# Storing the dense sum plainly, adding expert rows in the scatter, and one wait for three in the layernorm

## The chip, the cores and the metric

One Trainium2 chip, one of its cores. The metric is device time in microseconds (us) of that core. The engines are TensorE (PE; its weight loads are shown apart as PEld), VectorE (DVE), ScalarE (ACT), GpSimd (POOL) and SyncE (SP). SP and POOL issue DMA transfers here. In a row of the profile L897 is line 897 of the kernel.

## What is computed

A mixer, an attention and a mixture-of-experts feed-forward, in float32, over 64 sequences of 187 tokens (375 frames, cut to 374 and averaged in pairs), 128 features wide:

```python
h = tok(x)                                  # 4 rounds of tanh(X @ W_in[i] + b), z = |core| X X, tanh(z @ W_out[i] + b); mean; pairs averaged
h = h + attn(layernorm(h))                  # 8 heads: softmax(x Q x^T) x V
n = layernorm(h); logits = n @ gate_w.T     # top-1 of 8 experts, weight softmax over one value = 1
y = (silu(n @ w1[e].T) * (n @ w3[e].T)) @ w2[e].T       # e: the token's expert
y = y + gelu(n @ sw1.T) @ sw2.T             # shared expert, every token
out = h + y
```

## The kernel before

All five engines run programs of their own, tied by semaphores; the order on each engine is the order in which the code calls it.

**Phase 1.** 32 pairs of sequences go through a software pipeline. `iterations` (L96) runs `step(it, par)` on each engine for it = -2 to 33: the first six written out, then a hardware loop (`Fori`, L101) of twelve turns with two iterations each, then the rest written out. In one iteration the engines work on four pairs at once: mixer of pair it+2, layernorm and queries of it+1, scores and softmax of it, second layernorm of it-1, routing of it-2. VectorE's `step` (L828) holds the layernorms (`layernorm`, L720: three `bn_stats`, then three `bn_aggr`), the routing (`choose`, L768, and `place_rows`, L788) and most copies out of PSUM. `place_rows` writes each token's place in its expert's list twice: into `place_i` for the scatter of the normed rows, and into `place_all`, kept for all pairs (L807). `wait_apart` (L87) computes a semaphore's count in a register inside the loop and waits for it.

**Dense stage.** For each pair, PE runs the shared expert (`shared_up`, `shared_down`), ScalarE the gelu, and VectorE's `add_shared` (L820) adds the result to the residual `base`, which SP's `load_base` (L350) brought back from `h2_store`. GpSimd's `scatter_y` (L479) then scatters `base` row by row into `sorted_y`, at the places of `place_all`: three indirect DMAs per pair, 96 in all. Eight more write pad rows.

**Phase 2.** 101 tiles of 128 rows, each of one expert, written out for the first eight and last thirteen and looped in between (`tiles`, L108). SP loads the tile's normed rows with their row numbers (`load_rows`, L358) and its rows of `sorted_y` (`load_y`, L364) four tiles ahead. ACT and DVE copy the expert's two up matrices, PE multiplies (L1239 up, L1251 down), DVE adds `y_base` to the result into `res` (L975, two buffers), and GpSimd casts the row numbers (L563) and scatters `res` into the output (L565). SP's load for tile t+4 waits for the cast of tile t (L360). The first `load_y` waits until every `scatter_y` has landed (L423).

Of the kernel before, what the change touches and what calls it, by code (L numbers as in the profile page):

```python
# [41 lines left out]
D = 128  # L42
# [31 lines left out]
SENT = ((PAIRS, 9), (PAIRS, 11), (PAIRS + 1, 2), (PAIRS + 1, 5))  # L74
# [3 lines left out]
FIRST_ROWS = PAIRS - 6  # L78


def wait(eng, sem, count):
# [40 lines left out]
def has(tile):  # L122
    return not isinstance(tile, int) or 0 <= tile < TILES
# [7 lines left out]
def tower(nc, xT, w_in, b_in, w_out, b_out, core, q_w, v_w, gate_w, w1, w3, w2, sw1, sw2, out):  # L131
    ctx = ExitStack()
    with ctx:  # L133
        def sb(name, shape, dt=F32):
            return ctx.enter_context(nc.sbuf_tensor(name, shape, dt))

        def sem(name):
            return ctx.enter_context(nc.semaphore(name))
# [78 lines left out]
        place_all = sb("place_all", [128, PAIRS * RT], I32)  # L217
# [23 lines left out]
        tile_ids = [sb(f"tile_ids{i}", [128, 1], I32) for i in range(2)]  # L241
# [3 lines left out]
        y_base = [z_flat[i][:, IDW:IDW + D] for i in range(BANKED)]  # L245
        xgT = [xn[:, i, :] for i in range(2)]
        res = [h_raw[:, i, :] for i in range(2)]
# [44 lines left out]
        def probs_T_bank(n):  # L292
# [4 lines left out]
        sorted_y = nc.dram_tensor("sorted_y", (E * CAP + 128, D), F32, kind="Internal").ap()  # L297
# [5 lines left out]
            "filled", "dummy_rows", "dummy_y",  # L303
# [8 lines left out]
            "next_ok", "ids_stepped", "ids_ok", "place_kept", "pad_ok", "padded", "y_padded",  # L312
# [7 lines left out]
        y_scattered = [sem(f"y_scattered{i}") for i in range(BASES)]  # L320
        got_in = [sem(f"got_in{i}") for i in range(BANKED)]
        y_in = [sem(f"y_in{i}") for i in range(BANKED)]
        stored = [sem(f"stored{i}") for i in range(2)]
# [5 lines left out]
        def _(sp):  # L329
# [11 lines left out]
            sp.dma_start(sorted_y[E * CAP:E * CAP + 128, :], pad_row[:, 0:D]).then_inc(s["dummy_y"], 16)  # L341
# [8 lines left out]
            def load_base(k):  # L350

                if k >= BASES:
                    sp.wait_ge(y_scattered[k % BASES], k // BASES * RT * 16)
                sp.wait_ge(s["h2_stored"], (k + 1) * 16)
                sp.dma_start(base[k % BASES], h2_store[k * COLS:(k + 1) * COLS, :].rearrange("(t p) x -> p t x", t=RT))\
                  .then_inc(base_in[k % BASES], 16)

            def load_rows(t, n):  # L358

                place_t = sp.value_load(tab_row[0:1, bass.ds(t, 1)], min_val=0, max_val=E * REGION)  # L360
                sp.dma_start(got[n % BANKED], sorted_rows[bass.ds(place_t * 128, 128), :]).then_inc(got_in[n % BANKED], 16)
                return place_t

            def load_y(place_t, n):  # L364

                sp.dma_start(y_base[n % BANKED], sorted_y[bass.ds(place_t * 128, 128), :]).then_inc(y_in[n % BANKED], 16)
# [38 lines left out]
            for k in range(PAIRS):  # L405
                if 2 <= k < PAIRS - XS:
                    load_xs(k + XS)
                if k < 2 * E:
                    w_sb, w_up = (w1_sb, w1) if k % 2 == 0 else (w3_sb, w3)
                    part = slice(k // 2 * INNER, k // 2 * INNER + INNER)  # L410
                    sp.dma_start(w_sb[:, part], w_up[:, part]).then_inc(s["up_weights"], 16)
                if 2 <= k < PAIRS - 2:
                    load_base(k + 2)
                if k == FIRST_ROWS:
                    sp.wait_ge(s["dummy_rows"], 16)
                    sp.wait_ge(s["dummy_y"], 16)
# [4 lines left out]
                    first = [load_rows(t, t) for t in range(BANKED)]  # L421
# [13 lines left out]
            for par in range(2):  # L435
                sp.wait_ge(stored[par], 16 * ((TILES + 1 - par) // 2))
# [3 lines left out]
        def _(gp):  # L440
# [38 lines left out]
            def scatter_y(k):  # L479

                gp.wait_ge(s["place_kept"], k + 1)
                gp.wait_ge(s["base_ok"], k + 1)
                for t in range(RT):
                    gp.indirect_dma_start(sorted_y,
                                          bass.IndirectOffsetOnAxis(ap=place_all[:, k * RT + t:k * RT + t + 1], axis=0),
                                          base[k % BASES][:, t, :], None, bounds_check=E * CAP - 1,
                                          oob_is_err=False).then_inc(y_scattered[k % BASES], 16)

            def step(it, par):
                a, b, d, e = it + 2, it + 1, it - 1, it - 2  # L490
                for n in range(STEPS):
                    i, m = divmod(n, 3)
                    if isinstance(it, int) and (it, n) in SENT:
                        scatter_y(SENT.index((it, n)))
# [55 lines left out]
            for k in range(len(ADDED), PAIRS):  # L550
                scatter_y(k)
                for at, pads, cols, landed in ((len(ADDED), sorted_rows, IDW, "padded"),
                                               (len(ADDED) + E, sorted_y, D, "y_padded")):
                    if at <= k < at + E:
                        gp.indirect_dma_start(pads, bass.IndirectOffsetOnAxis(ap=pad_place[:, k - at:k - at + 1], axis=0),
                                              pad_row[:, 0:cols], None, bounds_check=E * CAP - 1,
                                              oob_is_err=False).then_inc(s[landed], 16)

            def scatter(t, n, turn):
                wait_apart(gp, got_in[n % BANKED], (turn * (LISTED // BANKED) + n // BANKED + 1) * 16, s["filled"])  # L560
                wait_apart(gp, stored[n % 2], (turn * (LISTED // 2) + n // 2) * 16, s["filled"])
                wait_apart(gp, s["res_ok"], t + 1, s["filled"])
                gp.tensor_copy(tile_ids[n % 2][:, :], got[n % BANKED][:, D:D + 1]).then_inc(s["tile_ids_ok"], 1)  # L563
                wait_apart(gp, s["tile_ids_ok"], t + 1, s["filled"])
                gp.indirect_dma_start(out, bass.IndirectOffsetOnAxis(ap=tile_ids[n % 2][:, :], axis=0),  # L565
                                      res[n % 2][:, :], None, bounds_check=ROWS - 1,
                                      oob_is_err=False).then_inc(stored[n % 2], 16)

            tiles(gp, scatter)
# [119 lines left out]
        def _(dve):  # L689
# [78 lines left out]
            def choose(e):  # L768

                wait_apart(dve, s["logits_ok"], e + 1, s["gp_const"])  # L770
                for t in range(RT):
                    dve.max(top[:, t, :], logits[:, t, :]).then_inc(s["top_ok"], 1)
                for t in range(RT):
                    wait_apart(dve, s["top_ok"], e * RT + t + 1, s["gp_const"])
                    dve.max_index(top_i[:, t, :], top[:, t, :], logits[:, t, :]).then_inc(s["topi_ok"], 1)
# [12 lines left out]
            def place_rows(e, par):  # L788
# [18 lines left out]
                dve.tensor_tensor(place_all[:, bass.ds(e * RT, RT)], place_f[:, :], pad_far[:, :], ALU.add)\  # L807
                   .then_inc(s["place_kept"], 1)
# [159 lines left out]
            def step2(t, n, turn):  # L968
                up_copy(t + 2, n + 2)
                hidden(t + 1, n + 1)  # L970

                wait(dve, stored[n % 2], (turn * (LISTED // 2) + n // 2) * 16)
                wait(dve, s["down_mm"], t + 1)
                wait(dve, y_in[n % BANKED], (turn * (LISTED // BANKED) + n // BANKED + 1) * 16)
                dve.tensor_tensor(res[n % 2][:, :], y_base[n % BANKED], y_ps[n % 2][:, 0:D], ALU.add)\  # L975
                   .then_inc(s["res_ok"], 1)
# [326 lines left out]
```

## Time and profile before

| | |
|---|---|
| three timed runs | 1650.0, 1655.74, 1655.78 us (median 1655.74) |
| profiled execution, its time and span | 1647.52 us, 1645.8 us |
| mean granted TensorE clock in it | 0.983 of full speed |
| busy share of PE, DVE, ACT, POOL | 96%, 63%, 57%, 56% |

Durations in the text come from the profiled execution, whose span runs from the first to the last instruction. Phase 1 lasts until about 1165 us, the dense stage to about 1341 us, phase 2 to the end. The hardware loop of phase 1 lies between about 180 and 1052 us. The profile counts register, branch and semaphore instructions as no busy time, so an engine that fetches or waits looks idle there.

### The profile page before, as it was taken

To read this page: it belongs to the slowest core of one execution; us is meant where nothing else is said; L and a number is where in the kernel's file an instruction comes from. 1 tells how busy PE (TensorE), PEld (TensorE's weight loads), DVE (VectorE), ACT (ScalarE), POOL (GpSimd) and SP (SyncE) were. 2 spreads that over 40 slices of the span, in tenths; PEclk is the share of its full clock that TensorE was granted. 3 is DMA by queue.
4 is the path that set the end of the run, shared out by engine and by line. 5 is a ranking of instruction groups with operands and counts; after the bars stand their busy time and mean duration, and the time that the engine had idled before them with its cause. 6 is when DMAs were issued, how large, how long until landed. Compare 5 with 4: busy or idle time off the path is not lost. (4 is left out here: it accounts for less than half of the span.)

```text
span 1645.8 us, 40525 instructions
## 1 busy us (share of the span) xinstructions
PE 1577.4 (96%) x11485; PEld 1307.8 (79%) x11486; DVE 1039.2 (63%) x2954; ACT 931.5 (57%) x2131; POOL 914.7 (56%) x1199
## 2 busy tenths in 40 slices
PE   6999999999999999999999999999999999999996
PEld 2787877777777787777878777788788789999996
DVE  2567776676767676676767667778530126777774
ACT  4666666565656565566656556665433334555553
POOL 6556666555656565555656555663377643444443
PEclk9999999999999999999999999999999999999998
DMA  3000010010001000000100001001165322222221
GB/s 122 11 28 27 25 35 25 29 33 24 24 24 33 24 27 26 27 31 24 33 25 24 29 24 33 24 24 51 59 199 166 121 71 62 72 72 70 70 70 40
DMA packets 82698, 79.92 MB, mean 49 GB/s; under 512 B 11816, under 2 KB 70828, under 8 KB 82448
## 3 DMA queue, kind: packets, MB, share of 16 engines
q1 hardware_dynamic: 72112, 58.70, 12.0%
q0 software_dynamic: 9888, 19.67, 3.4%
q8 instruction: 36, 0.59, 0.2%
q14 instruction: 86, 0.70, 0.1%
q10 hardware_dynamic: 576, 0.27, 0.1%
HBM read 46.22 MB, written 33.18 MB: 48 GB/s over the span
## 5 line engine op out<-in xcount | busy, mean ns | idle before, releaser
L477 POOL TENSOR_TENSOR sq<-xl 128x374 f32<-128x374 f32 x256 | 206.9, 812 | 279.7 <-ACT xl L590 276.6
L1062 PE MATMUL score_ps<-xnT,wide 128*128 128x187 f32 x1512 | 308.1, 327 | 0.0
L842 DVE TENSOR_REDUCE neg_max<-score_ps 128x2 f32<-128x374 f32 x378 | 205.9, 545 | 151.6 <-PE score_ps L1062 145.2
L1062 PEld LDWEIGHTS score_ps<-xnT,wide 128*128 128x128 f32 x1512 | 249.4, 193 | 38.6 <-issue 0.6
L1001 PE MATMUL side_ps<-sq,w_out_c 128*128 128x374 f32 x496 | 213.4, 513 | 6.0 <-POOL sq L477 5.9
L590 ACT ACTIVATE xl<-side_ps,b_in_sb 128x374 f32<-128x374 f32 x248 | 142.0, 572 | 118.1 <-PE side_ps L1001 116.4
L758 DVE COPY wide<-side_ps 128x384 f32<-128x384 f32 x256 | 142.3, 556 | 105.1 <-PE side_ps L1033 99.6
L529 POOL TENSOR_TENSOR z_sum<-z_sum,z 128x374 f32<-128x374 f32 x192 | 185.3, 977 | 41.8 <-ACT z L590 41.8
L590 ACT ACTIVATE z<-side_ps,b_out_sb 128x374 f32<-128x374 f32 x248 | 142.3, 574 | 112.9 <-PE side_ps L1001 111.8
L625 ACT ACTIVATE wide<-score_ps,neg_max 128x187 f32<-128x187 f32 x378 | 136.3, 415 | 88.0 <-DVE neg_max L842 85.8
L1031 PE MATMUL side_ps<-xnT,q_sb 128*128 128x256 f32 x512 | 155.8, 386 | 2.8 <-DVE wide L758 2.3
L1001 PE MATMUL side_ps<-xl,w_in_sb 128*128 128x374 f32 x372 | 157.6, 505 | 0.3
L625 ACT ACTIVATE prob<-score_ps,neg_max 128x187 f32<-128x187 f32 x378 | 135.9, 413 | 25.9 <-DVE neg_max L842 25.7
L565 POOL DMA_INDIRECT out_rows<-h_raw,tile_ids x101 | 98.5, 975 | 87.7 <-DMA out_rows<-h_raw,tile_ids 59.9
L541 POOL DMA_INDIRECT sorted_rows<-rows,place_i x96 | 98.9, 1030 | 80.4 <-issue 40.6
L1031 PEld LDWEIGHTS side_ps<-xnT,q_sb 128*128 128x128 f32 x512 | 89.6, 190 | 40.3 <-DVE wide L758 8.7
L600 ACT ACTIVATE pT<-bank 128x384 f32<-128x384 f32 x128 | 62.8, 491 | 95.0 <-PE bank L1082 94.8
L1239 PE MATMUL score_ps<-xn,up_w 128*128 128x128 f32 x808 | 108.1, 277 | 3.4 <-DVE up_w L952 3.4
L1033 PEld LDWEIGHTS side_ps<-xnT,q_sb 128*128 128x128 f32 x512 | 97.3, 190 | 13.2
L1239 PE MATMUL bank<-xn,up_w 128*128 128x128 f32 x808 | 107.6, 276 | 0.0
L837 DVE COPY pT<-bank 128x384 f32<-128x384 f32 x128 | 70.6, 551 | 53.7 <-issue 32.2
L1239 PEld LDWEIGHTS score_ps<-xn,up_w 128*128 128x128 f32 x808 | 99.6, 194 | 3.6 <-DVE up_w L952 3.6
(182 smaller groups left out, 3318.0 us busy)
## 6 DMA issues: line engine op xcount, KB each, us to landing
xin<-in_xT SPq DMA_DIRECT2D x32, 374.0 KB, 3.1
z<-sorted_rows SPq DMA_DIRECT2D x101, 66.0 KB, 1.8
z<-sorted_y SPq DMA_DIRECT2D x101, 64.0 KB, 1.9
h_store<-rows SPq DMA_DIRECT2D x32, 192.0 KB, 2.1
xn2T_store<-xn2T SPq DMA_DIRECT2D x32, 192.0 KB, 1.9
sq<-xn2T_store SPq DMA_DIRECT2D x32, 192.0 KB, 2.8
wide<-in_w SPq DMA_DIRECT2D x16, 256.0 KB, 3.8
w_sb<-in_w SPq DMA_DIRECT2D x1, 2048.0 KB, 9.0
```

What stands on the lines that cost most here:

```text
L477: gp.tensor_tensor(sq[i][:, h, :], xl[i][:, h, :], xl[i][:, h, :], ALU.mult).then_inc(s["squared"], 1)
L529: gp.tensor_tensor(z_sum[:, h, :], left[:, h, :], right[:, h, :], ALU.add)\
L541: gp.indirect_dma_start(sorted_rows, bass.IndirectOffsetOnAxis(ap=place_i[par][:, t:t + 1], axis=0), rows[par][:, t, 0:IDW], None, bounds_ ...
L565: gp.indirect_dma_start(out, bass.IndirectOffsetOnAxis(ap=tile_ids[n % 2][:, :], axis=0), res[n % 2][:, :], None, bounds_check=ROWS - 1, o ...
L590: act.activation(dst[:, h, :], mix_bank(a, u)[:, 0:FRAMES], ACT.Tanh, bias=bias[:, i:i + 1])\
L625: e = act.activation(prob[hp % 2][:, row, half * HALF:half * HALF + TOK], scores_in(c, n)[:, t, :], ACT.Exp, bias=neg_max[:, n % 4, t:t + 1])
L758: dve.tensor_copy(qx[p][:, j // 2, :, HALF * (j % 2):HALF * (j % 2) + HALF], src).then_inc(s["qx_ok"], 1)
L842: dve.tensor_reduce(neg_max[:, n % 4, :], scores_in(c, n), AX.X, ALU.max, negate=True)\
L1001: pe.matmul(mix_bank(a, u)[:, 0:FRAMES], w[:, i, :], rhs[:, h, :], start=True, stop=True)\
L1031: pe.matmul(out[:, :, main:main + 128], q_sb[:, j, :], xnT[p][:, :].rearrange("p (t n) -> p t n", t=RT)[:, 0::2, :], start=True, stop=True)
L1062: v = pe.matmul(out[:, t, :], q, xnT[p][:, half * HALF:half * HALF + TOK], start=True, stop=True)
L1239: m = pe.matmul(up_ps[2 * i + n % 2][:, c * 128:c * 128 + 128], up_w[n % SLOTS][:, i, c * 128:c * 128 + 128], xgT[n % 2][:, :], start=True ...
```

## The change

The output itself takes the dense sum: SP stores `base` into the output rows with one plain DMA per pair (`store_base`), and `scatter_y`, `sorted_y`, its pad rows, `place_all` and `load_y` go. In phase 2 DVE only copies the expert result into `res` (four buffers instead of two), and GpSimd's scatter adds it to the output rows in the transfer (`compute_op=ALU.add`), after it has waited once for all stores of `base`. GpSimd casts the row numbers of tile t+1 ahead of tile t's scatter, and SP's load for tile t+4 waits for the cast and for PE's transpose of tile t. In `layernorm` and `choose` one wait for the third count stands in place of three.

```diff
@@ load_base, store_base (SP)
-                    sp.wait_ge(y_scattered[k % BASES], k // BASES * RT * 16)
+                    sp.wait_ge(base_stored[k % BASES], k // BASES * 16)
...
+            def store_base(k):
+                sp.wait_ge(s["base_ok"], k + 1)
+                sp.dma_start(out[k * COLS:(k + 1) * COLS, :].rearrange("(t p) x -> p t x", t=RT), base[k % BASES])\
+                  .then_inc(base_stored[k % BASES], 16)
@@ SP, dense stage and phase 2
+                if k > 0:
+                    store_base(k - 1)
...
-            for slot in y_scattered:
-                sp.wait_ge(slot, 16 * PAIRS // BASES * RT)
-            sp.wait_ge(s["y_padded"], 16 * E)
-            for t in range(BANKED):
-                load_y(first[t], t)
-
+            store_base(PAIRS - 1)
             def more_rows(t, n, turn):
                 if has(t + BANKED):
                     wait(sp, s["tile_ids_ok"], t + 1)
-                    load_y(load_rows(t + BANKED, n), n)
+                    wait(sp, s["x_tr"], t + 1)
+                    load_rows(t + BANKED, n)
@@ GpSimd, phase 2
-            def scatter(t, n, turn):
...
+            def cast_ids(t, n, turn):
+                if has(t):
+                    wait_apart(gp, got_in[n % BANKED], (turn * (LISTED // BANKED) + n // BANKED + 1) * 16, s["filled"])
+                    wait_apart(gp, stored[n % RES], (turn * (LISTED // RES) + n // RES) * 16, s["filled"])
+                    gp.tensor_copy(tile_ids[n % RES][:, :], got[n % BANKED][:, D:D + 1]).then_inc(s["tile_ids_ok"], 1)
+
+            def add_to_out(t, n, turn):
+                wait_apart(gp, s["tile_ids_ok"], t + 1, s["filled"])
+                cast_ids(t + 1, n + 1, turn)
                 wait_apart(gp, s["res_ok"], t + 1, s["filled"])
...
+                gp.indirect_dma_start(out, bass.IndirectOffsetOnAxis(ap=tile_ids[n % RES][:, :], axis=0),
+                                      res[n % RES][:, :], None, bounds_check=ROWS - 1,
+                                      oob_is_err=False, compute_op=ALU.add).then_inc(stored[n % RES], 16)
+
+            cast_ids(0, 0, 0)
+            for slot in base_stored:
+                gp.wait_ge(slot, 16 * PAIRS // BASES)
+            tiles(gp, add_to_out)
@@ VectorE, layernorm (choose alike with top_ok)
+                wait_apart(dve, s[stat], n * RT + RT, s["gp_const"])
                 for t in range(RT):
-                    wait_apart(dve, s[stat], n * RT + t + 1, s["gp_const"])
                     dve.bn_aggr(mv[:, t, :], st[:, t, :]).then_inc(s[mean], 1)
@@ VectorE, place_rows
-                dve.tensor_tensor(place_all[:, bass.ds(e * RT, RT)], place_f[:, :], pad_far[:, :], ALU.add)\
-                   .then_inc(s["place_kept"], 1)
@@ VectorE, phase 2
-                wait(dve, stored[n % 2], (turn * (LISTED // 2) + n // 2) * 16)
+                wait(dve, stored[n % RES], (turn * (LISTED // RES) + n // RES) * 16)
                 wait(dve, s["down_mm"], t + 1)
-                wait(dve, y_in[n % BANKED], (turn * (LISTED // BANKED) + n // BANKED + 1) * 16)
-                dve.tensor_tensor(res[n % RES][:, :], y_base[n % BANKED], y_ps[n % 2][:, 0:D], ALU.add)\
+                dve.tensor_copy(res[n % RES][:, :], y_ps[n % 2][:, 0:D])\
                    .then_inc(s["res_ok"], 1)
```

On VectorE, in the loop of phase 1, the first layernorm before (REGISTER_ALU and ISA are register arithmetic):

```order
L84 REGISTER_ALU
L723 BN_STATS st<-h_raw 128x6 [waits h_out]
L723 BN_STATS st<-h_raw 128x6 x2
L91 ISA
L726 BN_AGGR mv<-st 128x2 [waits stat1,gp_const]
L91 REGISTER_ALU
L726 BN_AGGR mv<-st 128x2 [waits stat1,gp_const]
L91 REGISTER_ALU
L726 BN_AGGR mv<-st 128x2 [waits stat1,gp_const]
```

and the same place now:

```order
L84 REGISTER_ALU
L709 BN_STATS st<-h_raw 128x6 [waits h_out]
L709 BN_STATS st<-h_raw 128x6 x2
L91 ISA
L712 BN_AGGR mv<-st 128x2 [waits stat1,gp_const]
L712 BN_AGGR mv<-st 128x2 x2
```

Two register instructions and two waits are gone, which also take instructions of their own where one instruction can't hold them all. The same happens at the second layernorm and at `choose`. On VectorE in the same loop, the end of `place_rows` before:

```order
L802 TENSOR_REDUCE place_f<-place_of 128x3 [waits placeof_ok]
L84 REGISTER_ALU [waits placef_ok]
L805 TENSOR_TENSOR place_i<-place_f,pad_far 128x3 [waits scattered0]
L807 ISA
L807 TENSOR_TENSOR place_all<-place_f,pad_far 128x3
L84 ISA
L837 COPY pT<-bank 128x2x192 [waits pT_tr]
```

and now:

```order
L788 TENSOR_REDUCE place_f<-place_of 128x3 [waits placeof_ok]
L84 REGISTER_ALU [waits placef_ok]
L791 TENSOR_TENSOR place_i<-place_f,pad_far 128x3 [waits scattered0]
L84 ISA
L821 COPY pT<-bank 128x2x192 [waits pT_tr]
```

In all, the body of VectorE's loop (two iterations) has 259 instructions in the program before and 233 in the changed one, register and semaphore instructions included; ahead of the loop there are two fewer. The loop bodies of ScalarE (198), GpSimd (134) and PE keep their lengths. On GpSimd, in the loop of phase 2, a tile and the start of the next before:

```order
L115 ISA
L91 ISA [waits got_in0,filled]
L91 ISA [waits stored0,filled]
L563 CAST tile_ids<-z 128x1 [waits res_ok,filled]
L565 DMA out_rows<-h_raw,tile_ids 12288x128 [waits tile_ids_ok,filled]
L91 REGISTER_ALU [waits filled,stored1,got_in1]
```

and now:

```order
L115 ISA
L91 ISA [waits tile_ids_ok,filled]
L91 REGISTER_ALU [waits got_in1,filled]
L542 CAST tile_ids<-z 128x1 [waits stored1,filled]
L548 DMA out_rows<-h_raw,tile_ids 12288x128 [waits res_ok,filled]
L91 REGISTER_ALU
```

The cast stands now ahead of the wait for the result (`res_ok`), and is that of the next tile.

## Rows read from the trace of the kernel before

**Rows 1.** The page's busy times: engine, busy us, share of the span, instructions.

```profile
PE 1577.4 (96%) x11485; PEld 1307.8 (79%) x11486; DVE 1039.2 (63%) x2954; ACT 931.5 (57%) x2131; POOL 914.7 (56%) x1199
```

**Rows 2.** Waits of PE: line, releaser, us in total, times, longest.

```profile
PE side_ps L1041 <- DVE wide L758: 28.5, 11, 2.7
...
PE score_ps L1239 <- DVE up_w L952: 3.4, 1, 3.4
```

**Rows 3.** Timeline around one loop turn: start, us, engine, line, [idle before <-releaser].

```profile
323.33 0.55 DVE L895 COPY xn2T<-bank 128x384 f32<-128x384 f32 x1
...
323.83 0.57 ACT L590 ACTIVATE xl<-side_ps,b_in_sb 128x374 f32<-128x374 f32 x1 [0.45 <-PE side_ps L1001]
...
324.48 0.81 POOL L477 TENSOR_TENSOR sq<-xl 128x374 f32<-128x374 f32 x1 [0.57 <-ACT xl L590]
...
327.07 0.27 PE L1082 MATMUL bank<-ident,prob 128*128 128x128 f32 x1
328.29 0.56 DVE L837 COPY pT<-bank 128x384 f32<-128x384 f32 x1 [4.41 <-PE bank L1082]
...
329.82 0.38 PE L1041 MATMUL side_ps<-v_sb,xnT 128*128 128x128 f32 x1 [2.47 <-DVE wide L758]
```

**Rows 4.** Instruction queue, 323 to 330 us: packets, MB, share of 16 engines.

```profile
q14 instruction: 3, 0.02, 1.3%
```

**Rows 5.** The same queue, 357 to 395 us.

```profile
q14 instruction: 2, 0.02, 0.1%
```

**Rows 6.** The same queue over eleven turns, 252 to 1052 us.

```profile
q14 instruction: 55, 0.45, 0.2%
```

**Rows 7.** The same queue in the loop's first pass, 238 to 239 us.

```profile
q14 instruction: 2, 0.02, 6.2%
```

**Rows 8.** Timeline of DVE: the copy that ends iterations 5, 6 and 27.

```profile
251.94 0.55 DVE L895 COPY xn2T<-bank 128x384 f32<-128x384 f32 x1
...
289.16 0.55 DVE L895 COPY xn2T<-bank 128x384 f32<-128x384 f32 x1
...
1052.21 0.55 DVE L895 COPY xn2T<-bank 128x384 f32<-128x384 f32 x1
```

**Rows 9.** A stretch behind a turn: us, five engines' busy us, PEclk, DMA, GB/s.

```profile
401.00:407.00 6.00, 5.82 (x18) 4.47 (x19) 3.10 (x15) 2.92 (x8) 2.44 (x3) 0.50 0.21 61
```

**Rows 10.** Timeline at the start of phase 2.

```profile
1346.44 0.97 POOL L484 DMA_INDIRECT sorted_y<-xnT,place_all  x1 [0.31 <-issue]
...
1349.79 1.93 SPq L366 DMA_DIRECT2D z<-sorted_y  x4
1351.70 0.29 DVE L975 TENSOR_TENSOR h_raw<-z,bank 128x128 f32<-128x128 f32 x1 [5.60 <-DMA z<-sorted_y]
...
1352.97 0.58 PE L1239 MATMUL score_ps<-xn,up_w 128*128 128x128 f32 x1 [3.44 <-DVE up_w L952]
```

**Rows 11.** Timeline of PE: the down products of tiles 0, 1 and 99.

```profile
1344.79 1.06 PE L1251 MATMUL bank<-w_sb,sq 128*128 x8
...
1347.58 1.06 PE L1251 MATMUL side_ps<-w_sb,sq 128*128 x8
...
1630.77 1.06 PE L1251 MATMUL side_ps<-w_sb,sq 128*128 x8
```

**Rows 12.** Timeline of GpSimd: the last two scatters.

```profile
1633.52 0.97 POOL L565 DMA_INDIRECT out_rows<-h_raw,tile_ids  x1 [0.80 <-POOL tile_ids L563]
...
1635.49 0.97 POOL L565 DMA_INDIRECT out_rows<-h_raw,tile_ids  x1 [0.80 <-POOL tile_ids L563]
```

**Rows 13.** The output's scatters: time from issue to landing.

```profile
DMA to landing us min/median/max: 2.1/2.6/4.4
```

**Rows 14.** DMA issues: transfer, engine, count, KB, median us to landing.

```profile
z<-sorted_y SPq DMA_DIRECT2D x101, 64.0 KB, 1.9
```

**Rows 15.** Scatters of phase 1 on GpSimd: ns min/median/max.

```profile
L541 POOL DMA_INDIRECT sorted_rows<-rows,place_i x96: 966/974/1592, 136.6 to 1205.1; - x96
```

**Rows 16.** Waits of DVE in phase 2.

```profile
DVE sq L965 <- DVE sq L960: 16.5, 80, 0.2
```

More of the change, by code:

```diff
@@ L78 @@
 FIRST_ROWS = PAIRS - 6
+RES = 4
 def wait(eng, sem, count):
@@ L216, in tower @@
         place_i = [sb(f"place_i{i}", [128, RT], I32) for i in range(2)]
-        place_all = sb("place_all", [128, PAIRS * RT], I32)
         row_no = sb("row_no", [128, 1])
@@ L239, in tower @@
         tab_w = sb("tab_w", [1, TILES], I32)
-        tile_ids = [sb(f"tile_ids{i}", [128, 1], I32) for i in range(2)]
+        tile_ids = [sb(f"tile_ids{i}", [128, 1], I32) for i in range(RES)]
         z_flat = [z[i][:, :, :].rearrange("p a n -> p (a n)") for i in range(LAYERS + 1)]
         got = [z_flat[i][:, 0:IDW] for i in range(BANKED)]
-        y_base = [z_flat[i][:, IDW:IDW + D] for i in range(BANKED)]
         xgT = [xn[:, i, :] for i in range(2)]
-        res = [h_raw[:, i, :] for i in range(2)]
+        res = [h_raw[:, i, :] for i in range(RT)] + [h_res[0][:, 0, :]]
         half_tanh, gate_u, *hidT = (
@@ L319, in tower @@
         scattered = [sem(f"scattered{i}") for i in range(2)]
-        y_scattered = [sem(f"y_scattered{i}") for i in range(BASES)]
+        base_stored = [sem(f"base_stored{i}") for i in range(BASES)]
         got_in = [sem(f"got_in{i}") for i in range(BANKED)]
-        y_in = [sem(f"y_in{i}") for i in range(BANKED)]
-        stored = [sem(f"stored{i}") for i in range(2)]
+        stored = [sem(f"stored{i}") for i in range(RES)]
         block = ctx.enter_context(nc.Block())
@@ L420, in _ @@
                     sp.wait_ge(s["table_ok"], 4)
-                    first = [load_rows(t, t) for t in range(BANKED)]
-            for slot in y_scattered:
-                sp.wait_ge(slot, 16 * PAIRS // BASES * RT)
-            sp.wait_ge(s["y_padded"], 16 * E)
-            for t in range(BANKED):
-                load_y(first[t], t)
+                    for t in range(BANKED):
+                        load_rows(t, t)
+            store_base(PAIRS - 1)
             def more_rows(t, n, turn):
@@ L430, in more_rows @@
                     wait(sp, s["tile_ids_ok"], t + 1)
-                    load_y(load_rows(t + BANKED, n), n)
+                    wait(sp, s["x_tr"], t + 1)
+                    load_rows(t + BANKED, n)
             tiles(sp, more_rows)
-            for par in range(2):
-                sp.wait_ge(stored[par], 16 * ((TILES + 1 - par) // 2))
+            for i in range(RES):
+                sp.wait_ge(stored[i], 16 * ((TILES + RES - 1 - i) // RES))
         @block.gpsimd
@@ L477, in square @@
                 gp.tensor_tensor(sq[i][:, h, :], xl[i][:, h, :], xl[i][:, h, :], ALU.mult).then_inc(s["squared"], 1)
[L479 to L487, printed above, removed]
             def step(it, par):
@@ L492, in step @@
                     i, m = divmod(n, 3)
-                    if isinstance(it, int) and (it, n) in SENT:
-                        scatter_y(SENT.index((it, n)))
                     if runs(a) and m == 0:
@@ L549, in _ @@
             gp.wait_ge(s["pad_ok"], 1)
[L550 to L557, printed above, removed]
@@ L559, in scatter @@
-            def scatter(t, n, turn):
-                wait_apart(gp, got_in[n % BANKED], (turn * (LISTED // BANKED) + n // BANKED + 1) * 16, s["filled"])
-                wait_apart(gp, stored[n % 2], (turn * (LISTED // 2) + n // 2) * 16, s["filled"])
-                wait_apart(gp, s["res_ok"], t + 1, s["filled"])
[L563 to L567, printed above, removed]
@@ L569, in _ @@
-            tiles(gp, scatter)
+            for x in range(E):
+                gp.indirect_dma_start(sorted_rows, bass.IndirectOffsetOnAxis(ap=pad_place[:, x:x + 1], axis=0),
+                                      pad_row[:, :], None, bounds_check=E * CAP - 1,
+                                      oob_is_err=False).then_inc(s["padded"], 16)
+            def cast_ids(t, n, turn):
[3 more added lines that the diff above has]
+                    gp.tensor_copy(tile_ids[n % RES][:, :], got[n % BANKED][:, D:D + 1]).then_inc(s["tile_ids_ok"], 1)
@@ L772, in choose @@
                     dve.max(top[:, t, :], logits[:, t, :]).then_inc(s["top_ok"], 1)
+                wait_apart(dve, s["top_ok"], e * RT + RT, s["gp_const"])
                 for t in range(RT):
-                    wait_apart(dve, s["top_ok"], e * RT + t + 1, s["gp_const"])
                     dve.max_index(top_i[:, t, :], top[:, t, :], logits[:, t, :]).then_inc(s["topi_ok"], 1)
```

12 lines of the change are left out of this document (2 added, 10 removed).

## The prediction

> **What bounds the kernel now.** I read the busy times first, then PE's waits, then the timeline at the places those waits name. PE is busy for 96% of the span [rows 1], so an edit elsewhere pays only where PE stands still or runs at a low clock. PE's largest wait is 28.5 us in eleven pieces for a VectorE copy [rows 2]; eleven is the number of times the twelve-turn loop of phase 1 jumps back. The timeline of one jump [rows 3] shows why: VectorE ends its turn at 323.88 (323.33 plus 0.55) and starts nothing until 328.29, although its next input is old by then; PE reaches the end of what it can do without it at 327.34 and waits 2.47 us. ScalarE and GpSimd jump back in the same microseconds, and their idle times there are 0.45 and 0.57 us. What VectorE alone does is fetch code: three packets on the instruction queue lie in these 7 us [rows 4], two more later in the turn [rows 5], and in eleven turns there are 55, five a turn [rows 6]; since they keep VectorE's rhythm, none is left for the other loops. VectorE's loop does not stay in its instruction buffer; the others' loops do.
>
> The price of a turn is more than the wait. The copies that end iterations 5, 6, 7 and 27 are at 251.94, 289.16, 323.33 and 1052.21 [rows 3, 8]. The second iteration of a turn takes 323.33 - 289.16 = 34.17 us, the first, with the jump ahead of it, 37.22. All 22 iterations take 800.27; without jumps they would take 22 x 34.17 = 751.74. [...]
>
> Phase 2 has a second hole. The last `scatter_y` goes out at 1346.44, the loads of `sorted_y` start at 1349.79, the first result add waits for them until 1351.70, and PE waits 3.44 us behind it [rows 10]. With down products of tiles 0 and 1 2.79 us apart [rows 11], tile 99 would be due at 1344.79 + 99 x 2.79 = 1621.00; it comes at 1630.77. So 9.8 us are lost: the wait, a low-clock stretch behind it, and smaller waits for rows.
>
> **The change part by part.** *VectorE's loop.* Nine `wait_apart` calls per iteration (three sites of three) become three, and the `place_all` instruction with its address arithmetic goes. The body falls from 259 to 233 instructions. The six `max_index` of a turn run as two instructions each, so 265 become 239. How much a packet holds follows from the trace: the two later packets of a turn come an iteration apart, about 132 instructions, so a packet holds about 130. The body before is 2.04 packets long: it touches three packets, or four when it starts near a packet's end, and five fetches a turn fit four plus one fetched ahead. A body of 239 is 1.84 packets long and touches at most three wherever it starts; with one ahead that is four. Would four stay? ScalarE's loop of 198 instructions (1.5 packets) never fetches again. In the first pass two packets come at 238 us [rows 7], some 14 us before the first jump and thus about 57 us into a turn of 71.4 (251.94 to 323.33); an estimate from that share is that 160 of ScalarE's 198 instructions are behind it. VectorE's packets of this pass must lie elsewhere by its own rhythm, so one of the two is ScalarE entering a new packet, the other GpSimd. Counting 130 back, ScalarE's body begins about 30 instructions before the packet that ends there, so it touches three: with the one fetched ahead, four stay. I take the whole 48.5 us as gained. From the other side, if nothing changes at the jump the gain is 0.
>
> [...]
>
> What the merged waits cost: a wait for the third result right behind it exposes its completion, 0.2 us in the pair of [rows 16]. Three sites in 24 looped iterations put at most 0.6 us on VectorE in each, where PE waits for it nowhere but at the jumps [rows 2]; I take 0, and 2 us as the far end; the removed instructions could give back as much.
>
> *Dense stage.* 96 scatters and 8 pad writes leave GpSimd, which nobody waited for except at the end. SP gains 32 stores. Behind each in SP's queue stand a load of `base` and the load of the next `xs`, and the load of `base` now waits for the store of two pairs earlier; both loads are used two or more pairs later, so this cover hides them. If it were gone PE would wait once per pair. I take 0.
>
> *Start of phase 2.* DVE's first result no longer waits for a load. Late next is GpSimd's wait for the last store of `base`, but behind it stand only adds, with four `res` buffers ahead of PE, that is about 11 us. I take the 9.8 us as gained. The smaller waits for rows in it go because the cast, on which SP's load hangs, now comes a tile earlier: it follows the scatter of two tiles before instead of the result.
>
> *The adding scatter.* The trace shows none. GpSimd needs 1.97 us per tile when it goes flat out (1633.52 to 1635.49 [rows 12]) and has 2.79. The issue takes 0.97 us; bounds are 0.97 and twice that, with 1.59 as the longest scatter seen [rows 15]. I take 0.97 to 1.3, hidden. Landing: 2.6 us for the plain scatter, 4.4 at most [rows 13]; an add must also fetch the old row, and a load of such a tile takes 1.9 [rows 14], so 2.6 to 6.3, and I take 4.5. Nothing waits for that until the buffer comes round: the cast of tile t+4 stands ahead of the scatter of t+3, so three tiles (8.37 us) must hold landing plus about 1.0 of cast and issue; up to 7.4 us is free.
>
> *End.* The cast leaves the last step: the last scatter can start about 0.7 us earlier; the longer landing gives back up to 1.9. I take 0.
>
> Sum: 1647.52 - 48.5 - 9.8 = **1589 us**. The median of the runs is 8.2 us above the profiled execution. As a turn costs 3 us or more depending on how long PE stays at the low clock, I take this as more such stretches, which go with the stalls; if it were a constant, the runs would show 1597.
>
> **The rivals.** *The stall at the jump stays*, because fewer than four packets stay or the jump always fetches. For it: the length shrinks by only a tenth. Against it: ScalarE. Time: 1589 + 48.5 = 1638, up to 1646 if the runs' excess stays as well.
>
> *The adds bind GpSimd.* If one takes twice the descriptors, its issue takes 1.94 and a tile 2.94 us, 0.15 over PE's; 100 tiles make 15 us: 1604. Late casts then delay SP's loads and with them PE. For it: an add reads two sources. Against it: nothing in the rows says that an issue's time follows what the transfer does.
>
> *The adds land late*, which is the side of slower: `stored` gates the casts as above. Each us of landing beyond 7.4 costs 97 / 3 = 32 us. From 9.5 us of landing on, the kernel is slower than before; at 10 it takes 1672. For it: 128 rows of 512 bytes, each read, added and written. Against it: the longest landing of the plain scatter is 4.4.
>
> [...]
>
> **How the numbers follow.** Forecast (jump and phase 2 as summed, 1582 to 1600): 0.74. Adds bind GpSimd, 1600 to 1635: 0.09. Stall stays: 0.10. Adds land late: 0.05; the rest, 0.02, lies below 1582. 1580 to 1618 holds the first case and most of the second, about 0.8. This kernel's measurement can tell 0.5%, 8.3 us, from no change. Faster: the first two cases and most of the third, 0.91; within 0.5%: 0.04; slower: 0.05.
>
> **What the profile will show.** If right: no wait of PE at the values' product behind a jump, no instruction packets in the loop after its first pass, iterations all near 34.2 us, PEclk at full through phase 1; no gap of PE at the start of phase 2 and tiles 2.79 us apart to the end. Three packets behind each jump and a VectorE gap of 4 us would prove the first step wrong; tiles further apart with GpSimd's issue or the landing above their limits, the fourth.

## The result and the profile after

| | before | changed |
|---|---|---|
| timed runs, median | 1655.74 us (1650.0 to 1655.78) | 1586.97 us (1586.84 to 1587.83) |
| span of the profiled execution | 1645.8 us | 1585.0 us |
| mean granted TensorE clock in it | 0.983 | 0.997 |

The changed kernel takes 0.960 of the time (95% interval 0.957 to 0.963). The forecast was 1589 us, the range 1580 to 1618.

The page's busy times, against [rows 1]: PE stands still for 33 us instead of 68 and does the same instructions in 25 us less.

```profile
PE 1552.4 (98%) x11485; PEld 1290.5 (81%) x11486; DVE 1036.9 (65%) x2922; ACT 933.1 (59%) x2131; POOL 874.8 (55%) x1095
```

PE's waits, against [rows 2] (line, releaser, us in total, times, longest): both are gone. Nearly all that is left lies outside the loop, most of it in the fill of phase 1.

```profile
PE side_ps L984 <- POOL sq L472: 5.8, 5, 1.6
PE side_ps L984 <- DMA xin<-in_xT: 5.5, 1, 5.5
PE side_ps L1014 <- DVE wide L744: 2.4, 4, 0.9
```

The timeline of VectorE at the same jump as [rows 3], and then the copies that end iterations 5, 6 and 27, as in [rows 8]. The copy at 320.79 ends a turn, and the next turn's first copy starts 0.46 us later, not 4.96.

```profile
252.46 0.55 DVE L879 COPY xn2T<-bank 128x384 f32<-128x384 f32 x1
...
286.63 0.55 DVE L879 COPY xn2T<-bank 128x384 f32<-128x384 f32 x1
...
320.79 0.55 DVE L879 COPY xn2T<-bank 128x384 f32<-128x384 f32 x1
...
321.25 0.55 DVE L821 COPY pT<-bank 128x384 f32<-128x384 f32 x1
...
1003.62 0.55 DVE L879 COPY xn2T<-bank 128x384 f32<-128x384 f32 x1
```

From 252 to 1003 us the instruction queue moves no packet at all; before it moved 55 [rows 6]. The windows view of the loop and of most of phase 2 has PE standing still for 0.15 us in all and PEclk at 1.00 (us, busy us of PE, PEld, DVE, ACT, POOL, PEclk, DMA share, GB/s):

```profile
252.00:1004.00 752.00, 751.85 (x5462) 601.47 (x5461) 558.47 (x1674) 492.37 (x1168) 471.61 (x595) 1.00 0.09 28
1340.00:1560.00 220.00, 220.00 (x1974) 220.00 (x1974) 157.19 (x317) 119.02 (x238) 139.16 (x158) 1.00 0.36 47
```

The start of phase 2, against [rows 10] and [rows 11]: VectorE copies its first result at 1297.75 without a wait. GpSimd does wait, for the last store of `base`, and nobody waits for it. The last row is the down product of tile 99.

```profile
1296.04 0.47 POOL L542 CAST tile_ids<-z 128x1 int32<-128x1 f32 x1 [27.33 <-DMA out_rows<-xnT]
...
1296.53 1.06 PE L1234 MATMUL bank<-w_sb,sq 128*128 x8
...
1297.75 0.28 DVE L958 COPY h_raw<-bank 128x128 f32<-128x128 f32 x1
...
1298.83 1.60 POOL L548 DMA_INDIRECT out_rows<-h_raw,tile_ids  x1 [2.32 <-DVE h_raw L958]
...
1572.55 1.06 PE L1234 MATMUL side_ps<-w_sb,sq 128*128 x8
```

The adding scatter's line on GpSimd, its issue (ns min/median/max) and landing, against [rows 13], and then the cast's line:

```profile
L548 POOL DMA_INDIRECT out_rows<-h_raw,tile_ids x76: 1541/1549/1687, 1298.8 to 1576.8; - x76
...
DMA to landing us min/median/max: 2.7/3.3/3.6
```

```profile
L542 POOL CAST tile_ids<-z x101: 187/765/1035, 1268.5 to 1573.5; 128x1 int32<-128x1 f32 x101
```

The issue takes 1.55 us where the plain one took 0.97 [rows 12], the cast beside it 0.77, and the add lands in 3.3 us.

Where the 60.8 us between the two spans come from: the 22 looped iterations took 800.27 us and take 751.16 (49.1). Tile 0 to tile 99 took 285.98 us and takes 276.02 (10.0; the prediction's 9.8 took tiles 2.79 us apart, and they are 2.788). From tile 99 to the end of the span it was 15.0 us and is 12.45 (2.6). Against it stand 0.8 us, 0.5 ahead of the loop and 0.3 in the dense stage.

### The profile page after: what moved, and what is told of

Its sections match the earlier page's. It is cut to its first block, busy times and chain, and to the rows that moved or that the text cites. A ratio compares the mean times of both kernels' runs of the same rounds, so it can differ in the third digit from the quotient of the medians.

```text
span 1585.0 us, 39726 instructions
## 1 busy us (share of the span) xinstructions
PE 1552.4 (98%) x11485; PEld 1290.5 (81%) x11486; DVE 1036.9 (65%) x2922; ACT 933.1 (59%) x2131; POOL 874.8 (55%) x1095
## 4 chain that ended last, share of the span: by engine, by line
PE 94%; DVE 2%; POOL 2%; issue 1%; ACT 1%; DMA 0%; POOLq 0%; SPq 0%; ACTq 0%; DVEq 0%
PE side_ps L984 21%; PE score_ps L1045 15%; PE side_ps L1014 7%; PE bank L1222 6%; PE score_ps L1222 6%; PE bank L1129 5%; PE bank L1064 5%; PE side_ps L1016 3%; PE bank L1077 3%; PE side_ps L1234 3%; PE bank L1234 3%; PE score_ps L1114 3%; PE side_ps L1114 3%; PE bank L1065 2%; PE bank L1081 2%; PE bank L989 2%
## 5 line engine op out<-in xcount | busy, mean ns | idle before, releaser
L1045 PE MATMUL score_ps<-xnT,wide 128*128 128x187 f32 x1512 | 304.5, 324 | 0.0
L1045 PEld LDWEIGHTS score_ps<-xnT,wide 128*128 128x128 f32 x1512 | 245.9, 190 | 38.6 <-issue 0.6
L984 PE MATMUL side_ps<-sq,w_out_c 128*128 128x374 f32 x496 | 206.0, 497 | 6.7 <-POOL sq L472 5.8
L548 POOL DMA_INDIRECT out_rows<-h_raw,tile_ids x76 | 118.2, 1556 | 79.0 <-DVE h_raw L958 66.0
L542 POOL CAST tile_ids<-z 128x1 int32<-128x1 f32 x101 | 77.2, 765 | 128.6 <-DMA z<-sorted_rows 101.3
L1016 PE MATMUL side_ps<-xnT,q_sb 128*128 128x128 f32 x512 | 98.4, 274 | 0.0
```

Source lines behind the costliest of these rows:

```text
L984: pe.matmul(mix_bank(a, u)[:, 0:FRAMES], w[:, i, :], rhs[:, h, :], start=True, stop=True)\
L1016: pe.matmul(out[:, :, left:left + 64], q_sb[:, j, :], xnT[p][:, 128:256].rearrange("p (b n) -> p b n", b=2), start=True, stop=True)\
L1045: v = pe.matmul(out[:, t, :], q, xnT[p][:, half * HALF:half * HALF + TOK], start=True, stop=True)
```

## The experiments

**Is it the loop's length, its position in the packets, or the waits?** The prediction took the fall from 265 to 239 instructions as the cause. But the same fall could help by its place among the packets only, or through the waits themselves. A packet of the instruction queue is 0.45 MB / 55 = 8.2 KB of code [rows 6].

In the trace of the kernel before, VectorE has 265 instructions in each of the eleven turns from one jump to the next, register and semaphore instructions included: the 259 of the program and one more for each of the six `max_index`, which run as two each:

```profile
333.27 0.09 DVE L775 MATCH_VALUE_LOAD top_i<-top,logits 128x8 f32 x1
...
333.35 0.16 DVE L775 FIND_INDEX8 top_i<-top,logits 128x8 uint32<-128x8 f32 x1
```

The changed kernel has 239 in a turn. The two packets of [rows 5] start at 357.86 and 392.12 us, 34.26 us apart, where an iteration takes 34.17. In that turn and in the ten others VectorE has started 132 instructions behind the jump when the first of the two comes and 260 when the second does, so 128 lie between them. In the kernel with its waits taken apart, below, it has started 129 and 261, so 132 lie between; there the second comes when VectorE has already reached the jump. If the two are consecutive packets of VectorE's code, a packet holds 128 to 132, where the prediction had about 130. The expectations took 128. All of these are estimates, which the runs below narrow.

Counted back from when packets arrive in the first pass, the body before begins at instruction 127 of a packet (an estimate, which the runs below narrow too); the other kernels follow from their numbers of instructions ahead of the loop. The runs of this section were made in three groups, and the kernel before had a median of 1648.2, 1649.11 and 1648.75 us in them, so differences under 1 us between groups say nothing.

Ten more instructions ahead of the loop, the body untouched:

```diff
-            dve.memset(pooled[:, :], 0.0)
+            for c in range(10):
+                dve.memset(pooled[:, 32 * c:32 * c + 32], 0.0)
+            dve.memset(pooled[:, 320:], 0.0)
```

> The kernel before with one memset ahead of VectorE's loop cut into eleven, so ten more instructions ahead of the loop and nothing else. Theory A, position: the body (265 instructions) then starts 9 instructions into a packet of 128 instead of 127, touches three packets instead of four, all are kept, and the pause at the jump goes: 1655.7 - 49 = about 1607 us (1597 to 1609), no instruction packets inside the loop, turns of 34.1 us. Rival B, length: 265 instructions are too many wherever they start, so nothing changes: about 1655 us, two or three packets per jump. Rival C, the waits: the gain of the change came from the merged waits and the removed instruction of VectorE, so nothing changes here: about 1655 us.

Measured: 1597.42 us, 0.969 of before (0.966 to 0.972; before 1648.2 beside it). No packet from 252 to 1003 us, turns of 68.3 us instead of 71 to 74, and the wait at the jump is gone. The time lies at the lower end of what was expected, which was reckoned from 1655.7. What is left of PE's large waits is the one at the start of phase 2:

```profile
PE side_ps L1003 <- POOL sq L477: 6.6, 6, 1.6
PE side_ps L1003 <- DMA xin<-in_xT: 5.4, 1, 5.4
PE score_ps L1241 <- DVE up_w L954: 3.3, 1, 3.3
```

So 51 us come from ten instructions that do nothing new. Length alone (B) and the waits (C) fall. Only VectorE's program was edited, so the packets that went with it were VectorE's, as the prediction had it.

The merged waits alone, in the kernel before (`choose` alike with `top_ok`):

```diff
+                wait_apart(dve, s[stat], n * RT + RT, s["gp_const"])
                 for t in range(RT):
-                    wait_apart(dve, s[stat], n * RT + t + 1, s["gp_const"])
                     dve.bn_aggr(mv[:, t, :], st[:, t, :]).then_inc(s[mean], 1)
```

> The kernel before with the merged waits alone (layernorm and choose); the places are still kept and the rows still scattered and gathered. The body is 243 instructions, starting 127 into a packet: 127 + 243 = 370, three packets. Theory A and rival B both expect the pause at the jump gone: about 1607 us (1597 to 1609). Had the pause come from the step of VectorE that keeps the places, or from GpSimd's scatters inside the loop, it would stay: about 1655 us.

Measured: 1598.3 us, 0.969 (0.966 to 0.972), no packet from 252 to 1003 us. The scatters and the step that keeps the places are still there, so by themselves they don't make the stall.

The changed kernel with its waits taken apart again (`layernorm`; `choose` alike):

```diff
-                wait_apart(dve, s[stat], n * RT + RT, s["gp_const"])
                 for t in range(RT):
+                    wait_apart(dve, s[stat], n * RT + t + 1, s["gp_const"])
                     dve.bn_aggr(mv[:, t, :], st[:, t, :]).then_inc(s[mean], 1)
```

> The changed kernel with the waits of layernorm and choose taken apart again: plain store, adding scatter, no kept places, four result buffers. The body is 261 instructions, starting 125 into a packet: 125 + 261 = 386, two instructions into a fourth packet. Theory A: the pause at the jump is back, by two instructions: 1587 + 49 = about 1636 us (1628 to 1640). Rival B (length, limit somewhere between 243 and 265): 1587 or 1636. If nothing of it hangs on packets and the removed instruction made the gain: 1587 us.

Measured: 1644.45 us, 0.997 of before (0.996 to 0.999), above the expected 1628 to 1640. The stall is back, and a little longer than before: 34.5 us against 28.5 [rows 2]. First PE's wait, then the instruction queue from 252 to 1003 us, then VectorE at one jump:

```profile
PE side_ps L1024 <- DVE wide L744: 34.5, 11, 3.3
```

```profile
q14 instruction: 54, 0.44, 0.2%
```

```profile
326.84 0.55 DVE L879 COPY xn2T<-bank 128x384 f32<-128x384 f32 x1
330.60 0.56 DVE L821 COPY pT<-bank 128x384 f32<-128x384 f32 x1 [3.21 <-issue]
333.01 0.55 DVE L826 TENSOR_REDUCE neg_max<-score_ps 128x2 f32<-128x374 f32 x1 [1.86 <-issue]
```

VectorE now pauses twice behind the jump, for 3.21 and 1.86 us, with nothing in the profile to wait for. The 22 looped iterations take 811.79 us, 11.5 more than in the kernel before and 60.6 more than in the changed one. Phase 2 keeps its gain: tile 0 to tile 99 takes 276.02 us, as in the changed kernel. So the store, the adding scatter and the four buffers still bring their 10 us and a shorter end, and the longer stall eats them; this, about 12 us more stall than the theory's 49, is why the run missed its range.

The same kernel with the memset cut into eleven:

```diff
-            dve.memset(pooled[:, :], 0.0)
+            for c in range(10):
+                dve.memset(pooled[:, 32 * c:32 * c + 32], 0.0)
+            dve.memset(pooled[:, 320:], 0.0)
```

> The kernel of the run before it (changed kernel with its waits taken apart, body 261) with the memset ahead of the loop cut into eleven, so that the body starts 7 into a packet: 7 + 261 = 268, three packets. Theory A: no pause, about 1587 us (1585 to 1590); the merged waits are then worth nothing by themselves, as the prediction had it. Rival B, length: as the run before it, about 1636 us if that one paused. Rival C, the waits: each of the eight separate waits costs VectorE some 0.1 us or more on the path, 1590 us or above.

Measured: 1586.36 us (1586.21 to 1586.81), no packet from 252 to 1003 us. The merged waits are worth nothing by themselves that these runs can tell: the changed kernel's two medians, 1586.97 and 1587.62, differ from each other about as much. In all six kernels the stall comes exactly where the estimated start plus the length passes three packets of 128 (384): 392 and 386 stall; 274, 370, 268 and 364 don't.

How far does this hang on the estimates? Without any start and packet size the runs say that bodies of 239 and 243 stay and those of 261 and 265 don't, and that 261 and 265 stay too when they begin ten instructions later. Taken with the author's theory, that a body stalls when it touches a fourth packet, the six results leave 118 to 128 instructions to a packet. Not more, since 261 stall in a place at least three ahead of a packet's end; not fewer, since 243 still fit from a start at most eight ahead of it. With 128 they leave only 126 or 127 as the start in the kernel before: its 265 stall from a start of 120 on, and the 261 that begin two earlier only where that start is 126 or more.

That four packets stay and one more is fetched ahead is the author's estimate. The trace of the kernel before shows five packets a turn, three of them right behind the jump [rows 4] and the two later ones [rows 5] one at a time, from 357 to 370 and from 390 to 395 us:

```profile
q14 instruction: 1, 0.01, 0.3%
```

```profile
q14 instruction: 1, 0.01, 0.4%
```

Five packets fit four touched and one ahead; no run was made to test how many stay.

**The adding scatter.** The changed kernel again, as the measure for the runs beside it:

> The changed kernel once more, as the measure for the runs beside it: 1587 us (1586 to 1588).

Measured: 1587.62 us (1587.15 to 1587.87). With a plain scatter:

```diff
-                                      oob_is_err=False, compute_op=ALU.add).then_inc(stored[n % RES], 16)
+                                      oob_is_err=False).then_inc(stored[n % RES], 16)
```

> The changed kernel with a plain scatter in place of the adding one; the output's rows are then overwritten, so the addition of expert and base row is left out. Theory: the add costs GpSimd 1.55 us an issue instead of 0.97, and a longer landing, both hidden, so the time is within 1 us of the changed kernel, 1587 us; issue 0.97 us and landing about 2.6 us again. Where the add made the end shorter or longer, that is seen here: the last scatter's start to the end of the span took 10.3 us before and 8.2 us after. Rival: the adds are partly on the path (GpSimd 2.3 us busy of 2.79 a tile), and the plain scatter is faster by more than 2 us.

Measured: 1589.89 us (1588.71 to 1591.38), 2.3 us *slower* than the adds, which neither the theory nor the rival had. The issue falls back to 0.97 us and the landing to 2.3 (the scatter's line again); the cast's median falls to 0.20.

```profile
L548 POOL DMA_INDIRECT out_rows<-h_raw,tile_ids x76: 972/974/1112, 1299.1 to 1576.9; - x76
...
DMA to landing us min/median/max: 2.1/2.3/3.5
```

Tile 0 to tile 99 takes 276.02 us in both, so the add is fully hidden. The difference is the end: from the last scatter's start to the end of the span, 10.4 us here (1576.86 to 1587.3), 8.2 in the changed kernel (1576.81 to 1585.0), 10.3 before (1635.49 [rows 12] to 1645.8). What fills it is a drain of GpSimd's, 10.42, 8.33 and 10.26 us long in the traces.

Two result buffers and index columns instead of four:

```diff
-RES = 4
+RES = 2
```

> The changed kernel with two result buffers and two index columns instead of four. GpSimd casts the indices of tile t+1 before it adds tile t, and that cast then waits for the landing of tile t-1. By the prediction's landing (4.5 us taken, free to 7.4 with four buffers) the landing comes on the path: 3.1 us (landing) + 0.2 to 0.8 (cast) + 0.8 (until the add starts) = 4.1 to 4.7 us a tile instead of 2.79, so 101 x 1.3 to 1.9 = 130 to 190 us more: 1715 to 1780 us. Rival: the landing signals as the plain scatter's does and two buffers do, as they did before: 1587 us.

Measured: 1744.54 us, 1.058 of before (1.056 to 1.059). GpSimd's casts wait for landings (line, releaser, us, times, longest). From tile 0 to tile 99 a tile takes 4.30 us on average; the one in the timeline takes 4.45: 3.62 us from the add at 1401.84 to the cast at 1405.46, for landing and its signal, then 0.18 for the cast and 0.65 until the next add.

```profile
POOL tile_ids L542 <- DMA out_rows<-h_raw,tile_ids: 179.3, 99, 2.9
```

```profile
1401.84 1.81 POOL L548 DMA_INDIRECT out_rows<-h_raw,tile_ids  x1 [0.63 <-DVE h_raw L958]
1405.46 0.18 POOL L542 CAST tile_ids<-z 128x1 int32<-128x1 f32 x1 [1.81 <-DMA out_rows<-h_raw,tile_ids]
1406.29 1.78 POOL L548 DMA_INDIRECT out_rows<-h_raw,tile_ids  x1 [0.65 <-DVE h_raw L958]
```

This is the rival "the adds land late", made real by two buffers: 157 us more than with four. The cast ahead of the scatter makes the landing a link of every tile's chain, and only the number of buffers keeps it off the path.

**The start of phase 2.** The kernel with the eleven memsets, where the first four tiles take their base rows from elsewhere, without waiting for the last scatter:

```diff
+            for t in range(BANKED):
+                sp.dma_start(y_base[t], h2_store[t * 128:t * 128 + 128, :]).then_inc(y_in[t], 16)
             for slot in y_scattered:
                 sp.wait_ge(slot, 16 * PAIRS // BASES * RT)
             sp.wait_ge(s["y_padded"], 16 * E)
-            for t in range(BANKED):
-                load_y(first[t], t)
```

> The kernel before with VectorE's packets moved (as in the run with eleven memsets), and the base rows of the first four tiles taken from rows stored long before, without the wait for the last scatter; the first four tiles' sums are then not those of the reference. The prediction's third term: TensorE's 3.3 us stall at the start of phase 2 and the low clock behind it hang on that wait, so both go: 1597.4 - 8.5 = about 1589 us (1587 to 1591), the 2 us to the changed kernel being the end. Rival: the start of phase 2 waits for VectorE's weights copies or for the rows whatever the base does: about 1597 us.

Measured: 1594.01 us (1592.1 to 1595.99), between the two. VectorE's wait is gone, but SyncE's wait for the last scatter still stood ahead of the row loads of tiles 4 and up, and PE waited for those:

```profile
PE bank L1225 <- DMA z<-sorted_rows: 3.1, 2, 2.8
```

So SyncE's wait was moved behind the loads of tiles 4 to 7, whose base rows too came from elsewhere:

```diff
...
+                if isinstance(t, int) and t < BANKED:
+                    wait(sp, s["tile_ids_ok"], t + 1)
+                    load_rows(t + BANKED, n)
+                    sp.dma_start(y_base[n], h2_store[t * 128:t * 128 + 128, :]).then_inc(y_in[n], 16)
+                    if t == BANKED - 1:
+                        for slot in y_scattered:
+                            sp.wait_ge(slot, 16 * PAIRS // BASES * RT)
...
```

> The run with early base rows once more, now with the first eight tiles' base rows from rows stored long before and SyncE's wait for the last scatter moved behind them (in that run the wait stood ahead of the gathers of tiles 4 and up, and TensorE waited 2.8 us for such rows instead of 3.3 us for VectorE); the first eight tiles' sums are then not those of the reference. If the whole loss at the start of phase 2 hangs on waiting for the last base scatter: no stall and no low clock there, first tiles as in the changed kernel, 1597.4 - 7 = 1590.5 us (1589 to 1592); what is left to the changed kernel is the end (2 us). Rival: something else in the gathers of two tensors holds the start: 1594 us again.

Measured: 1592.09 us (1591.42 to 1592.96), just past the upper end of what was expected. Windows of the first tiles, first of the kernel with the eleven memsets, then of this one:

```profile
1298.00:1310.00 12.00, 8.19 (x57) 7.75 (x56) 4.58 (x10) 3.18 (x7) 3.78 (x7) 0.86 0.22 66
```

```profile
1298.00:1310.00 12.00, 12.00 (x108) 11.91 (x107) 8.74 (x18) 6.61 (x13) 6.54 (x10) 1.00 0.24 69
```

PE no longer stops, and the low clock behind the stop is gone. Tile 0 to tile 99 took 284.2 us with the wait, 280.7 with half of it moved, 278.1 here, 276.0 in the changed kernel. So 6.1 us hung on waiting for the last scatter; the last 2.1 are small waits for rows later on (2.0 us in four pieces). In the changed kernel they are gone; whether by the earlier cast, as predicted, or because SyncE loads one tensor a tile instead of two, no run tells.

**The end.** Two runs on GpSimd's drain: the last scatter alone made plain, and GpSimd waiting for the landed adds as SyncE does.

```diff
-                                      oob_is_err=False, compute_op=ALU.add).then_inc(stored[n % RES], 16)
+                                      oob_is_err=False, **({} if isinstance(t, int) and t == TILES - 1 else dict(compute_op=ALU.add))).then_inc(stored[n % RES], 16)
```

> The changed kernel with the last tile's scatter plain and the other hundred adding (the base of that tile's rows is not added). GpSimd's drain at the end took 10.3 us with plain scatters and 8.3 us with adding ones, and nothing else runs by then. If the kind of the last scatter sets it: drain 10.3 us, 1587.6 + 2 - 0.5 = about 1589 us. If it is set by what all of them left behind (descriptors in the queue, buffers): 8.3 us, about 1587 us.

Measured: 1587.32 us (1586.96 to 1587.65), drain 7.86 us. The kind of the last scatter does not make it longer.

```diff
             tiles(gp, add_to_out)
+            for i in range(RES):
+                gp.wait_ge(stored[i], 16 * ((TILES + RES - 1 - i) // RES))
```

> The changed kernel with GpSimd too waiting at its end for the four semaphores of the landed adds, which SyncE alone waited for. If the drain runs a fixed time from its own start: it starts at the last landing, some 2.5 us later, and the end comes at 1590 us. If the drain waits for the transfers and then takes its own time from the last issue: 1587.6 us, no change. If it is the transfers in flight that make it long: it becomes short, 1583 us, faster than the changed kernel.

Measured: 1588.85 us (1587.95 to 1589.01), drain 6.44 us from 1580.53. None of the three cases came out as stated. The drain starts 3.5 us later than in the run of the changed kernel beside the plain one (1577.02) and is 1.9 shorter, and from the last scatter's start to the end of the span it is 9.6 us instead of 8.2. So 6.4 us of drain are left when all adds have landed: part of it overlaps the transfers and most of it doesn't. All kernels with plain scatters drain for 10.3 to 10.4 us, those with adds throughout and four buffers for 8.3 to 8.4, the one with two buffers for 9.4. What it works off stays open. No run beat the changed kernel by more than runs differ.

## Why the prediction was right, step by step

*The bound.* Right: PE's stops and the low clock behind them were nearly the whole price, 58 of the 60.8 us.

*VectorE's loop, 48.5 us.* Right in size (49.1): the term is 800.27 less 751.74. PE's waits are 28.5 us of it [rows 2]; the rest was put to PE's low clock, which the trace shows as a PEclk of 0.50 from 401 to 407 us, behind a jump [rows 9], and which is at 1.00 from 252 to 1004 us in the changed kernel. Right too in what VectorE does at the jump, as far as the runs show it: the bodies of 265 and 261 come with 55 and 54 packets in the loop, and they come with none when they begin ten instructions later. That the jump fetches because the body touches four packets and needs a fifth ahead, while four stay, is an estimate that fits the six results and that no run tested. The prediction said that a body of 2.04 packets touches three "or four when it starts near a packet's end"; it did not follow this up, and by these results it is the heart of the matter. With the estimated 128 to a packet a body of 265 stalls only when it starts at one of the last eight instructions of a packet; by the runs the one before did. What the change brought here is a body that by this estimate fits wherever it starts (257 or fewer); ten instructions more ahead of it did as much. The first rival fell: no packet comes from 252 to 1003 us. ScalarE's example pointed the right way; that its body touches three packets stayed an estimate, which no run tested.

*Merged waits, 0.* Right: 1586.36 us apart, 1587.62 merged.

*Dense stage, 0.* Right: from the last looped copy to tile 0's down product 292.6 us before, 292.9 now.

*Start of phase 2, 9.8 us.* Right (10.0). Its parts were shown in the kernel with the eleven memsets, where the loss is 8.2 us: the wait and the low clock behind it 6.1, the small waits for rows 2.1. What removes the small waits was argued and not shown.

*The adding scatter, hidden.* Right. The issue was taken as 0.97 to 1.3 us and is 1.55, more than that but inside the bounds; the landing was taken as 4.5 and is 3.3. GpSimd's 1.55 us for the issue and 0.77 for the cast fit 2.79 a tile even one behind the other. The second rival needed 1.94. The third needed 9.5 us of landing with four buffers; with two, 3.4 us were enough.

*The end, 0.* A term mis-sized by 2.6 us, outside its bounds (0.7 us gained to 1.9 lost): the last scatter starts 0.46 us earlier behind tile 99's product, and GpSimd's drain, which the prediction did not consider, is 1.9 us shorter with adds. This is about the distance of the forecast from the result.

*The medians.* The median of before was taken to hold more low-clock stretches behind its stalls than its profiled execution. The runs agree: the runs of a kernel without stalls at the jump spread over 0.6 to 3.9 us, and the medians lie within 3 us of the spans; the kernel before ranged from 1644 to 1656. Its runs beside the experiments have their mean granted clock on record: 0.984 in the fastest, 1644.21 us, 0.977 in the slowest, 1653.68. For the three runs of the result no clock is on record, so for their 8 us it stays an inference.

## What to carry to other kernels

When one engine pauses at every jump of a hardware loop with nothing to wait for, look for packets on the instruction queue in that stretch (55 here), and shift its loop body by a few instructions first, which here took ten small instructions, left no packet in the loop and brought 51 us. A gain that seems to belong to an edit (fewer waits) can belong to its place in the code; undo the edit and keep the place before you believe it. An add in the scatter was free here because the engine that issues it had time in every tile (1.55 us for the issue and 0.77 for the cast, of 2.79) and four result buffers stood between it and its landing (3.3 us); with two it cost 157 us.

## What was not expected of the hardware

- Two instructions in the fourth packet cost no less than eight (by the estimated start and 128 to a packet): 60.8 us between the spans of the kernel with a body of 261 in its two places (1645.3 and 1584.5), and 50.3 between those of the kernel before and with the eleven memsets (1645.8 and 1595.5).
- An adding scatter of 128 rows of 512 bytes takes 1.55 us to issue, against 0.97 for a plain one, and lands in 3.3 us instead of 2.3. A cast of one column on GpSimd takes 0.77 us beside it and 0.20 us beside plain ones.
- GpSimd's drain at the end takes 6.4 to 10.4 us in these runs, is the last thing in the span, and is shorter with adds than with plain scatters.
- PE's stop of 3.3 us at the start of phase 2 was followed by a low clock (0.57 from 1306 to 1310 us in the kernel with the eleven memsets), its stop of 2.8 us with the early rows was not:

```profile
1306.00:1310.00 4.00, 4.00 (x21) 3.94 (x22) 2.21 (x5) 1.07 (x3) 1.64 (x4) 0.57 0.19 56
```

```profile
1306.00:1310.00 4.00, 2.96 (x25) 2.90 (x26) 0.72 (x2) 1.50 (x3) 0.27 (x2) 1.00 0.26 67
```
